# Seven block products over all eight chunks of z, with two of the blocks taking turns in one place

**Profile.** One profiled execution on the slowest core, in us unless ns is written; L12 is line 12 of the kernel. 1 busy time (PEld: TensorE's weight loads), 2 busy tenths in 40 slices (PEclk: granted clock), 3 DMA queues, 4 the chain that ended last, 5 costly groups with the idle time before them and its releaser, 6 DMA issues.

```text
span 502.0 us, 8828 instructions
## 1 busy us (share of the span) xinstructions
PE 493.8 (98%) x2594; PEld 424.3 (85%) x2594; DVE 366.7 (73%) x631; ACT 322.9 (64%) x765; POOL 176.8 (35%) x212
## 2 busy tenths in 40 slices
PE   8999999999999999999999999999999999999995
PEld 5888888888888888888888888888888888888884
DVE  1888977778595986859678594977859498685824
ACT  4768555776576676666666667667757666766433
POOL 1040232244324344432534423344433334442103
PEclk8999999999999999999999999999999999999998
DMA  8983351322414033242412424232242413323112
GB/s 252 409 330 107 126 169 63 102 88 87 170 64 168 25 124 126 84 147 84 136 53 84 168 84 147 73 108 93 84 168 80 151 26 131 118 86 125 44 42 84
DMA packets 23285, 60.36 MB, mean 120 GB/s; under 512 B 2528, under 2 KB 3680, under 8 KB 23264
## 3 DMA queue, kind: packets, MB, share of 16 engines
q1 hardware_dynamic: 23264, 60.11, 35.0%
HBM read 43.32 MB, written 16.78 MB: 120 GB/s over the span
## 4 chain that ended last, share of the span: by engine, by line
PE 97%; ACT 1%; issue 1%; DVE 0%; POOL 0%; DVEq 0%; POOLq 0%; ACTq 0%
PE z_ps L360 63%; PE odd_side L415 9%; PE m_ps L360 8%; PE conv_ps L360 8%; PE odd_side L360 4%; PE m_ps L393 2%; PE conv_ps L393 1%; PE z_ps L393 1%; PE odd_side L458 0%; PE z_ps L474 0%; ACT squares L699 0%; ACT squares L707 0%; PE m_ps L474 0%; DVE x_keep L1124 0%; DVE zb L947 0%
## 5 line engine op out<-in xcount | busy, mean ns | idle before, releaser
L1151 POOL TENSOR_TENSOR x_keep<-x_keep,zb 128x512 f32<-128x512 f32 x28 | 52.1, 1860 | 162.7 <-DVE zb L947 162.7
L625 ACT ACTIVATE conv_ps<-odd_side,row_add 128x128 f32<-128x128 f32 x224 | 62.4, 343 | 47.2 <-DVE yt L874 35.5
L1141 POOL TENSOR_TENSOR x_in<-x_in 128x256 f32<-128x256 f32 x56 | 48.0, 856 | 104.1 <-DMA x_in<-in_xc 104.1
L874 DVE STREAM_TRANSPOSE yt<-conv_ps 128x512 f32<-128x512 f32 x58 | 41.2, 710 | 38.0 <-PE conv_ps L360 31.9
L858 DVE TENSOR_TENSOR y_lo<-yt,y_hi 128x384 fp32r<-128x384 f32 (+3 forms) x124 | 62.7, 545 | 2.4 <-DVE x_keep L981 2.1
L360 PE MATMUL z_ps<-w_hi,y_hi 128*128 128x512 f32 x156 | 61.6, 395 | 0.1
L603 ACT ACTIVATE y_hi<-yt 128x384 fp32r<-128x384 f32 (+3 forms) x124 | 45.1, 417 | 25.8 <-DVE yt L874 25.8
L360 PE MATMUL z_ps<-w_lo,y_hi 128*128 128x512 f32 x156 | 61.1, 392 | 0.0
L360 PE MATMUL z_ps<-w_hi,y_lo 128*128 128x512 f32 x156 | 60.7, 389 | 0.0
L858 DVE TENSOR_TENSOR xs_lo<-x_in,xs_hi 128x768 fp32r<-128x768 f32 x56 | 52.9, 945 | 3.6 <-DVE x_keep L981 3.2
L947 DVE TENSOR_TENSOR zb<-z_ps,e_kept 128x512 f32<-128x512 f32 x28 | 19.2, 686 | 46.2 <-PE z_ps L360 45.8
(11 more groups left out here) (160 smaller groups left out, 1263.4 us busy)
## 6 DMA issues: line engine op xcount, KB each, us to landing
x_keep<-in_x SPq DMA_DIRECT2D x32, 512.0 KB, 4.4
out<-x_keep SPq DMA_DIRECT2D x31, 512.0 KB, 2.9
x_in<-in_xc SPq DMA_DIRECT2D x58, 260.0 KB, 2.8
t_raw<-in_w SPq DMA_DIRECT2D x9, 256.0 KB, 8.6
t_raw<-in_w SPq DMA_DIRECT2D x4, 512.0 KB, 8.4
late_pieces<-in_w SPq DMA_DIRECT2D x4, 512.0 KB, 11.4
second_x<-in_xc SPq DMA_DIRECT2D x4, 260.0 KB, 9.4
n_raw<-in_w SPq DMA_DIRECT2D x3, 256.0 KB, 3.0
```

Source lines behind the costliest of these rows:

```text
L625: put = act.activation(conv_bank(t, g)[:, n, :, :], odd_ps[:, n, :].unsqueeze(1).to_broadcast([P, 2, I]), ACT.Identity, bias=row_add[:, g, ...
L874: dve.transpose(yt[:, y_slot(t, g), :, :].rearrange("p n j -> p (n j)"), conv_bank(t, g).rearrange("p n s i -> p (n s i)")).then_inc(y_tur ...
L1141: pool.tensor_tensor(first[:, :, 1:], even[:, :, 0:I], odd[:, :, 1:], ALU.subtract).then_inc(differences_ready, 1)
L1151: pool.tensor_tensor(kept, kept, zb[:, :], ALU.add).then_inc(x_added[2 * w + 1], 1)
```

**Timings so far.**

| | us |
|---|---|
| median of 3 runs (lowest, highest) | 503.95 (503.67, 506.06) |
| the profiled execution's own time | 503.86 |
| its span | 502.0 |
| TensorE busy (share) | 493.8 (98%) |
| VectorE busy (share) | 366.7 (73%) |
| ScalarE busy (share) | 322.9 (64%) |
| GpSimd busy (share) | 176.8 (35%) |
| chain that ended last, TensorE's share | 97% |
| DMA moved | 60.36 MB, mean 120 GB/s |

**Task.**

```python
c = grouped_conv(x, weight, groups=4, taps=9) + (cond @ c_weight.T + bias)[:, :, None]   # 64 x 64 x 1024
z = c @ W.T + b                                   # W is 1024 x 1024
u = einsum('bsd,edr->ebsr', c, A)                 # 128 columns in all
m = einsum('ebsr,ero,e->bso', u, B, p)
gamma = minimum(0.5 * norm(z) / (norm(m) + 1e-6), 1)      # norms over the last axis
out = x + z + gamma * m
```

**Patch.** The seven products now go over all eight chunks, each four chunks deep (SU = 4), and the plain products are gone. The larger sums of W don't all fit: N4 and T2 share one place in `w_hi`/`w_lo`, called TURNS. Both are made at the start, written to memory (`in_turn`), and in each step T2 and then N4 is loaded from there (two loads of 1 MB each for either). Product 7 is put into bank 2 and is gathered from there before the N4 product goes on in it; `zb` has a place for each tile. The orders on VectorE, ScalarE and GpSimd are rearranged for that.

```diff
-SU = 3
-PLAIN = 2 * SU
+SU = KT // 2
-B11, B21, B22, N4 = range(4)
-T1, T2, T3 = range(3)
+B11, B21, B22, TURNS = range(4)
+T1, T3 = range(2)
+N4, T2 = range(2)
...
+            def load_turn(j):
+                for part, v in enumerate((w_hi, w_lo)):
+                    sp.dma_start(words(v), in_turn[j, part, :, :]).then_inc(turns_loaded[j], 16)
+            def load_n4(f):
+                sp.wait_ge(p6_done, snapped(f - 1))
+                load_turn(N4)
+            def load_t2(f):
+                sp.wait_ge(z_done[2], snapped(f + 1))
+                load_turn(T2)
...
 # sync, step: the order of the issues
                 load_group(t, 3)
+                if not is_step(t, 2):
+                    load_n4(f)
                 store(f - 1, 1 - par, 1)
...
                     load_group(t + 1, 1)
+                if is_step(t, 2):
+                    keep(N4)
+                else:
+                    load_t2(f)
+                if more:
                     load_group(t + 1, 2)
...
 # tensor, step
-                product(0, y_of(par, SU, 0), w_of(B21))
-                plain(f, par, 0, 0).then_inc(z_done[0], 1)
+                product(0, y_of(par, SU, 0), w_of(B21)).then_inc(z_done[0], 1)
                 conv_rest(t, 0)
                 u(f, par)
                 pe.wait_ge(s_lo_ready, 2 * r + 2)
-                product(1, s_of(S2), t_of(T2)).then_inc(p6_done, 1)
+                    pe.wait_ge(turns_loaded[T2], 32 * r)
+                product(1, s_of(S2), w_of(TURNS)).then_inc(p6_done, 1)
...
-                product(1, s_of(S4), w_of(B22))
-                plain(f, par, 0, 1).then_inc(z_done[1], 1)
+                    product(1, s_of(S4), w_of(B22)).then_inc(z_done[1], 1)
...
-                product(2, y_of(par, SU, 1), w_of(N4))
-                plain(f, par, 1, 0).then_inc(z_done[2], 1)
+                pe.wait_ge(zb_ready[1], f - 1)
+                pe.wait_ge(turns_loaded[N4], 32 * r + 32)
+                product(2, y_of(par, SU, 1), w_of(TURNS)).then_inc(z_done[2], 1)
                 conv_rest(t, 3)
-                plain(f, par, 1, 1).then_inc(z_done[3], 1)
...
 # vector, step
-                    gather_z(f - 1, 1)
                     x_low(t, 1)
                     s_low(f, 1)
                     add_z(f, par, 0, turn)
                 turn_y(t, 0)
+                x_low(t, 2)
...
                 y_low(t, 1 - par, 0)
+                    gather_z(f, 1)
                 turn_y(t, 1)
                 gather_z(f, 0)
...
 # gpsimd, step: add_zb(f - 1, ., 1) no longer stands ahead of differ(t, 2); add_zb(f, ., 1) is ahead of differ(t + 1, 0)
```

More of the change, by code:

```diff
@@ L57, in build @@
         with ExitStack() as head:
-            t_raw = head.enter_context(nc.sbuf_tensor("t_raw", [P, 3, SU, BANK], F32))
-        t_lo = sb("t_lo", [P, 3, SU, BANK], F32R)
+            t_raw = head.enter_context(nc.sbuf_tensor("t_raw", [P, 2, SU, BANK], F32))
+        t_lo = sb("t_lo", [P, 2, SU, BANK], F32R)
         with ExitStack() as head:
             late_pieces = head.enter_context(nc.sbuf_tensor("late_pieces", [P, 4, O], F32))
-        t_hi = sb("t_hi", [P, 3, SU, BANK], F32R)
-        wc_hi, wc_lo = (sb(f"wc_{h}", [P, KT - PLAIN, O], F32R) for h in ("hi", "lo"))
+        t_hi = sb("t_hi", [P, 2, SU, BANK], F32R)
         y_hi, y_lo = (sb(f"y_{h}", [P, MAIN + 2 * TWICE, P], F32R) for h in ("hi", "lo"))
@@ L128, in build @@
             sem(s) for s in ("toep_summed", "toep_hi_ready", "toep_ready", "w_hi_ready", "w_ready"))
-        t_summed, t_hi_ready, t_ready, n4_summed, n4_hi_ready, n4_ready, b_differs = (
-            sem(s) for s in ("t_summed", "t_hi_ready", "t_ready", "n4_summed", "n4_hi_ready", "n4_ready", "b_differs"))
+        t_summed, t_hi_ready, t_ready, n4_summed, turns_hi_ready, turns_ready, b_differs = (
+            sem(s) for s in ("t_summed", "t_hi_ready", "t_ready", "n4_summed", "turns_hi_ready", "turns_ready",
+                             "b_differs"))
+        kept, turns_loaded = ([sem(f"{s}{j}") for j in range(2)] for s in ("kept", "turns_loaded"))
         a_hi_ready, a_ready, pb_scaled, pb_hi_ready, pb_ready = (
@@ L137, in build @@
             [sem(f"{s}{j}") for j in range(4)] for s in ("z_done", "z_seeded", "x_added", "z_squared"))
-        e_seeded, e_ready, zb_ready = (sem(s) for s in ("e_seeded", "e_ready", "zb_ready"))
+        e_seeded, e_ready = (sem(s) for s in ("e_seeded", "e_ready"))
+        zb_ready = [sem(f"zb_ready{w}") for w in range(W2)]
         differences_ready, conv_seeded = (sem(s) for s in ("differences_ready", "conv_seeded"))
@@ L162, in half_of, with w_part @@
             return v[:, h * BANK:(h + 1) * BANK]
-        def w_part(main, plain, k):
+        def w_part(v, k):
             h, part = divmod(k, 4)
[L166 to L170, removed]
+            block = ((B11, B21), (TURNS, B22))[h][part // 2]
+            return v[:, block, part % 2 * 2:part % 2 * 2 + 2, :]
         def w_raw(k):
@@ L174, in w_raw, with w_block @@
             return piece.rearrange("p (k o) -> p k o", k=2)
[L176 to L179, removed]
+        def w_block(v, k, h):
+            return v[:, ((B11, TURNS), (B21, B22))[k // SU][h], k % SU, :]
         def raw_piece(k, h):
-            for part, chunks in enumerate(PIECES[h]):
-                if k in chunks:
-                    return ffn_w[4 * h + part, :, chunks.index(k) * BANK:(chunks.index(k) + 1) * BANK]
+            return ffn_w[4 * h + k // 2, :, k % 2 * BANK:(k % 2 + 1) * BANK]
         def raw(t, g):
@@ L204, in y_tile @@
         def y_tile(v, sv, t, par, k, w):
-            if k < SU or (k < PLAIN and w == 0):
-                return main_of(v, sv, t)[:, k + w * PLAIN, :]
-            return twice_of(v, par)[:, k - PLAIN if w == 0 else k - SU + KT - PLAIN, :]
+            if k < SU or w == 0:
+                return main_of(v, sv, t)[:, k + w * KT, :]
+            return twice_of(v, par)[:, k - SU, :]
         def of_group(v, g):
@@ L215, in y_parts @@
             if g < 2:
[L216 to L219, removed]
+                return ((slice(0, KT), of_group(once[:, 0:KT, :], g)),)
+            return (slice(0, SU), of_group(once[:, KT:MAIN, :], g)), (slice(SU, KT), of_group(twice, g))
         def y_slot(t, g):
@@ L303, in _ @@
             for i in range(SU):
-                for place, (k, h) in ((t_raw[:, T1, i, :], (i, 0)), (t_raw[:, T2, i, :], (i + SU, 1)),
-                                      (t_raw[:, T3, i, :], (i, 1))):
+                for place, (k, h) in ((t_raw[:, T1, i, :], (i, 0)), (t_raw[:, T3, i, :], (i, 1))):
                     sp.dma_start(place, raw_piece(k, h)).then_inc(t_loaded[i], 16)
+            sp.wait_ge(w_ready, WCH)
+            for i in range(SU):
+                sp.dma_start(t2_raw[:, i, :], raw_piece(i + SU, 1)).then_inc(t_loaded[i], 16)
             sp.wait_ge(conv_done, 2 * G)
@@ L327, in _, with words, keep @@
             store(0, 0, 0)
+            def words(v):
+                return v[:, TURNS, :, :].rearrange("p i c -> p (i c)").bitcast(F32)
+            def keep(j):
+                sp.wait_ge(turns_ready, j + 1)
+                for part, v in enumerate((w_hi, w_lo)):
+                    sp.dma_start(in_turn[j, part, :, :], words(v)).then_inc(kept[j], 16)
+            def load_turn(j):
+                for part, v in enumerate((w_hi, w_lo)):
+                    sp.dma_start(words(v), in_turn[j, part, :, :]).then_inc(turns_loaded[j], 16)
[5 more added lines that the diff above has]
+                load_turn(T2)
             def step(t, par, turn):
@@ L332, in step @@
                 load_group(t, 3)
+                if is_step(t, 3):
+                    sp.wait_ge(kept[N4], 32)
+                    sp.wait_ge(kept[T2], 32)
+                if not is_step(t, 2):
+                    load_n4(f)
                 store(f - 1, 1 - par, 1)
@@ L400, in u @@
                     pieces = [(side, slice(0, W2))]
-                    if is_step(f, 1) and SU <= k < PLAIN:
+                    if is_step(f, 1) and k >= SU:
                         pieces = [(side[:, w * P:(w + 1) * P], slice(w, w + 1)) for w in range(W2)]
@@ L421, in classical @@
                             [(y_tile(y_hi, s_hi, f, par, k, w), y_tile(y_lo, s_lo, f, par, k, w),
-                              w_block(w_hi, wc_hi, k, h), w_block(w_lo, wc_lo, k, h)) for k in chunks])
-            def plain(f, par, w, h):
-                return classical(f, par, w, h, range(PLAIN, KT))
+                              w_block(w_hi, k, h), w_block(w_lo, k, h)) for k in chunks])
             def product(bank, left, right):
@@ L549, in step @@
                 pe.wait_ge(s_lo_ready, 2 * r + 2)
-                product(1, s_of(S2), t_of(T2)).then_inc(p6_done, 1)
+                if is_step(t, 3):
+                    pe.wait_ge(turns_ready, 2)
+                else:
+                    pe.wait_ge(turns_loaded[T2], 32 * r)
+                product(1, s_of(S2), w_of(TURNS)).then_inc(p6_done, 1)
```

(137 more changed lines are left out.)

65 lines of the change are left out of this document (26 added, 39 removed).

**Predicted.** The prediction took a loop through TensorE and VectorE, 29.8 us a step, to bound the changed kernel. 14 x 0.0 to 0.1, plus 2, minus 1 gave about 504, lowered to 502.5 us, range 494 to 512.

**Effect.** Run time went up by 0.87%.

| | before | after |
|---|---|---|
| median, us (lowest, highest; 7 runs each) | 503.95 (502.88, 506.06) | 507.91 (506.70, 510.15) |
| ratio to before, 95% interval | | 1.0087 [1.0066, 1.0108] |
| span of the profiled execution, us | 502.0 | 505.9 |
| TensorE busy, us | 493.8 | 492.4 |
| DMA, MB | 60.36 | 122.23 |

The account below looks back on a forecast made before the run.

Parts of the forecast that it names:

- TensorE bounds the kernel before, 0.23 us a matmul, 9.6 us at stake: TensorE never waits inside a 29.76 us step; 42 fewer 512-column matmuls save 9.6 us if it stays the bound.
- 1.1 us to spare: Kernel before: margin between the second s_lo's end at 300.26 and product 6, which needs it, at 301.35.
- A loop through VectorE leaves the step at 29.8 us: Product 6 to end of bank 1, then VectorE to second s_lo: 12.6 + 17.1 + 0.1 us, no gain a step.
- VectorE's stretch: VectorE from end of bank 1 to second s_lo: 17.4 us before, about 17.1 us forecast after the change.
- GpSimd's addition moves away and 0.8 us of the second s_lo may come back: On VectorE, the second s_lo took 2.06 us beside busy GpSimd; 0.8 us may return even with four chunks.
- The loads land in time but delay input groups: DMA queue: 4.2 MB more a step, about 8 us with latency, in TensorE windows of 11 to 12 us.
- The sum: Whole kernel: 14 x 0.0 to 0.1, plus 2, minus 1, given as about 504 us, then lowered to 502.5.
- 2 to 4 us before step 3: One-time cost at the start for the larger sums and writing both blocks to memory.
- a pull to the lower side: Lowering of the total from about 504 to 502.5 us, as the loop is uncertain by half a microsecond a step.
- The rival that was named (519 us): Delayed input group puts GpSimd beside second s_lo; loop 31 us, 13 steps lose 1.2 us each; slower overall: 0.33.

**Why the prediction was wrong.**

The prediction was 502.5 us with a range of 494 to 512; measured were 507.91 us. The time lies in the range, but the kernel became slower by 0.9% (ratio 1.0087, interval 1.0066 to 1.0108) where a small gain was the likeliest case.

**The main cause.** TensorE's three matmuls fewer in each step, worth 0.69 us of 29.76, were taken back by two short pauses of TensorE, 0.5 to 0.8 us together, because the plain products and the old orders had covered a wait for ScalarE and VectorE. The first pause is ahead of the odd part of the convolution's group 3, whose xs_lo ends at 290.45 and whose matmul starts at 290.51; the second, 8 us later, is ahead of the odd part of the next step's group 0, whose xs_lo ends at 298.68 and whose matmul starts at 298.73. With only that first group's xs_hi and xs_lo moved into the idle time of ScalarE and VectorE, the changed kernel took 500.30 us, 7.6 us less, about 6.2 of it in the steps from 4 on, and seven of its eleven full steps took 29.08 to 29.12 us. That shows where the loss in the steps arose and that it was waiting, not work.

What had covered the waits is read from the timelines; no run takes it apart. For the first pause, the product into bank 1 and its plain chunks were 15 matmuls long and are now 12, so TensorE comes 0.68 us sooner, and ScalarE's order now has the squares of zb (about 0.6 us) ahead of the xs_hi. Before, the xs_lo was done 0.31 us early. GpSimd adds a part, with the first difference of an input group that comes late behind the loads: in three full steps it ended 0.12 to 0.15 us into the xs_lo, which took 0.96 us, and the pause was 0.1; in seven it ended 0.26 to 0.41 us into it, the xs_lo took 1.07 to 1.22, and the pause was 0.2 to 0.34. For the second pause, TensorE has six matmuls fewer (1.4 us) between the two odd parts, and VectorE works from one xs_lo to the other almost without a break.

Beside that, 4.0 us came once, while the two blocks were made, written to memory and first loaded: 1.25 ahead of the `u` of step 3, which no run took apart, and 2.73 between it and that of step 4. The later steps lost 0.65 us in all and the end gave back 0.73. Together these are the 3.9 us by which the span grew.

**TensorE bounds the kernel before, 0.23 us a matmul, 9.6 us at stake: right in the price, but there was less room behind it than was thought.** With three matmuls fewer in a step the kernel before took 499.44 us: 4.5 of 8.9 us came. Most steps then took 29.47 us, so it was only 0.3 us a step from VectorE's pace, where the prediction had read 1.1 us to spare.

**A loop through VectorE leaves the step at 29.8 us: the number came out (29.81), the place was wrong, so the number was in part luck.** The prediction followed VectorE to the second s_lo and product 6 and took that for the end of the wait. The terms that it gave for VectorE's stretch add up to 17.2 us and not to its 17.1; 17.0 were measured. After the change that s_lo ended 0.1 to 0.6 us before TensorE needed it, close, but early. With the s_lo moved ahead of another write, where it ended 0.7 us early or more, the kernel took 507.70 us, no change. What bound were earlier results of the same stretch, the xs_lo of group 3 and the xs_lo of the next step's group 0. I had not set any row of theirs against the matmul that waits for them. With the sums narrowed, which shortens only the way to the second of them and to the s_lo, 504.53 us were measured: 3.4 us less, where 7 to 9 were expected had the s_lo set the step.

**GpSimd's addition moves away and 0.8 us of the second s_lo may come back: mostly right in size.** Before, it took 2.05 us against 0.95 for the first s_lo, 1.1 over; with four chunks it took 1.75 against 1.22, 0.5 over. So 0.6 of the 0.8 us came. The rest did not, as an input group's differences on GpSimd (302.23 to 304.29) ran beside it in place of the addition.

**The loads land in time but delay input groups: right in the steady steps, wrong at the first use.** No steady step waited for a block. Between the `u` of step 3 and that of step 4 TensorE waited 0.62 us for N4 and 1.66 us for a seeding that ScalarE reached late. Without the loads of each step (T2 stayed in the place, also for the product that wants N4) that one distance was 30.19 us in place of 32.49, so the loads made most of this loss. The same kernel took 512.44 us, as GpSimd's addition then held group 3's xs_lo up (2.02 us in place of 0.9), so taking the loads away does not give the steady loss back.

**The sum: the failed step.** Three things put it on the wrong side. For the start I gave 2 to 4 us before step 3 and set 2 in the sum; measured were 4.0, of which 2.73 came behind the `u` of step 3, where the first loads of the blocks and the input groups behind them were put at nothing. Then the addition was wrong: 503.95, 0 to 1.4 for the steps, plus 2, minus 1 is 505.0 to 506.4 and not "about 504", so the terms themselves already spoke for a slower kernel. Then I took 1.5 us off as "a pull to the lower side", for which no row stood. With 4.0 for the start, 0.65 for the steps and 0.7 back at the end the sum is 507.9. The rival that was named (519 us) rested on GpSimd working beside the second s_lo; it did so, and that write still was not late.

What stays open is how the 2.73 us divide between the late N4 and the input groups behind it. Issuing one group ahead of N4 in step 3 gave 31.71 us for that distance and 509.01 us in all. Kernels that leave the queue's order in step 3 as it was had 31.3 to 32.5 us there, so that difference says nothing.

**What to carry to other kernels.**

When matmuls are taken out between a producer and its consumer, ask for every wait of the consumer's engine how long the work that is taken out had covered it: write down, for each result that TensorE reads, when it is ready and when it is wanted, not only for the last one on the busy engine. Look for short pauses among the weight loads too: here the list of waits had 7.4 us of them there and 0.7 us among the matmuls. Where a write is late and its engine stood idle just before, exchanging two instructions can be worth more than the whole change (7.6 us here, of which 6.2 in the steps that were changed, against 4). Give what a change costs once, the first use of a loaded block included, a term of its own, add the terms up again before forecasting from them, and take nothing off without a row.

**What the runs showed of the hardware.**

- VectorE and GpSimd held each other up, and a small shift in time decides who pays. An xs_lo of 768 columns took 0.9 us alone and 2.02 us where GpSimd's addition had begun 0.10 us before it (289.30 to 290.61; the xs_lo ended at 291.42, 0.81 us behind). In the kernel before, an xs_lo that had begun first (297.34) took 0.95 us, and the addition beside it 1.95 us in place of 1.3. The Trainium skill, SBUF — State Buffer, section "SBUF: two separate sides", says that the two engines share a pair of ports under an exclusive lock, which whoever starts first keeps for the whole instruction. By that rule the late starter waits and then takes nearly its full time, and both traces agree.
- In the changed kernel GpSimd's first difference of an input group had begun ahead of group 3's xs_lo in ten of the eleven full steps, and in each the xs_lo ended 0.81 to 0.84 us behind it.
- With only group 3's xs_hi and xs_lo moved earlier, the slowest full step (30.75 us) had such a meeting among its delays: GpSimd's addition began at 433.79, a sum on VectorE at 434.04, and the sum took 1.52 us in place of 0.41.
- 62 MB more of loads in nearly the same span did not slow the engines' instructions: a 512-column matmul cost 0.229 us with and without them, and a transposition on VectorE took 0.71 us in both. The same section says that DMA and engines reach SBUF by separate sides; the traces agree.
- A pause of TensorE costs more than the wait itself. Behind each, the first 256-column matmul held the next for 0.22 or 0.23 us in place of 0.12, at full granted clock (1.00 in this stretch, 2.4 GHz).
- Removing traffic made the kernel slower: 512.44 us without the loads of each step, 507.91 with them, by the order in which GpSimd's and VectorE's instructions then met.
